# Diagonal weight matrices of a sparse graph layer: ScalarE copies with a per-row scale in place of VectorE products

## The edit

The product of the identity with the slot weights, one VectorE instruction for all slots of a segment, becomes one ScalarE copy of the 128x128 identity for each slot, with the slot's column of weights as a per-row scale. ScalarE makes the diagonals of the first four segments in one go, after it has copied the heavy rows' `s` and ahead of all gelus; a semaphore `light_put` tells it that the weights are final. For each later segment it makes them just ahead of the wait for the adds of that segment.

```diff
+            def diags(first, last):
+                for seg in range(first, last):
+                    for k in range(SLOTS_OF_SEG[seg]):
+                        ins = nc.scalar.activation(diag[:, FIRST_SLOT[seg] + k, :], ident[:, :], ACT.Copy,
+                                                   scale=top_w[:, seg, k:k + 1])
+                    ins.then_inc(diag_ready, 1)
+
             def slots(first, last):
                 for p in range(first, last):
                     seg, lo, hi = PIECES[p]
+                    if seg >= EARLY_DIAGS and lo == 0:
+                        diags(seg, seg + 1)
                     act.wait_ge(added, p + 1)
...
             prepare(0)
+            act.wait_ge(masks, 1)
+            act.wait_ge(signs_ready, TILES)
+            act.wait_ge(light_put, 1)
+            diags(0, EARLY_DIAGS)
             slots(0, EARLY)
...
-            def diags(first, last):
-                for seg in range(first, last):
-                    n = SLOTS_OF_SEG[seg]
-                    v.tensor_tensor(diag[:, FIRST_SLOT[seg]:FIRST_SLOT[seg] + n, :],
-                                    ident[:, :].unsqueeze(1).broadcast_to([P, n, P]),
-                                    top_w[:, seg, 0:n].unsqueeze(2).broadcast_to([P, n, P]),
-                                    ALU.mult).then_inc(diag_ready, 1)
-
...
             v.wait_ge(chunks_ready, 1)
-            diags(0, EARLY_DIAGS)
+            v.sem_inc(light_put, 1)
             adds(0, EARLY)
...
             for seg in range(EARLY_DIAGS, SEGS):
-                diags(seg, seg + 1)
                 adds(done, SEG_END[seg])
```

More of the change, by code:

```diff
@@ L246, in layer @@
         diag_ready = sem("diag_ready")
+        light_put = sem("light_put")
         summed = sem("summed")
```

## What the kernel has to compute

```python
s = x @ msg_w[:, :D].T
d = x @ msg_w[:, D:].T
messages = gelu(s[:, None, :] + d[None, :, :] + msg_b)
aggregated = einsum('ijd,ij->id', messages, adj)
new_feats = concatenate([x, aggregated], -1) @ upd_w.T + upd_b
h = gelu(new_feats) + x
out = layernorm(x + layernorm(h) * ln_w + ln_b)
```

## Baseline

| | before |
|---|---|
| median of 3 runs (lowest to highest) | 185.46 us (183.71 to 186.24) |
| profiled execution, its time / span | 183.78 us / 182.0 us |
| mean granted TensorE clock | 0.639 |
| VectorE busy | 151.2 us (83%) |
| GpSimd busy | 114.2 us (63%) |
| TensorE matmul busy | 104.8 us (58%) |
| ScalarE busy | 85.3 us (47%), 99 instructions |
| products of the diagonals, VectorE | 15.5 us in 15, 1.00 us each in the chain of waits (7 slots) |
| adds of `s`, VectorE | 15.6 us in 17, 1.00 us each in the chain of waits (7 slots) |

### One profiled run, no edit

One profiled execution on the slowest core, in us unless ns is written; L12 is line 12 of the kernel. 1 busy time (PEld: TensorE's weight loads), 2 busy tenths in 40 slices (PEclk: granted clock), 3 DMA queues, 4 the chain that ended last, 5 costly groups with the idle time before them and its releaser, 6 DMA issues.

```text
span 182.0 us, 1970 instructions
## 1 busy us (share of the span) xinstructions
PE 104.8 (58%) x442; PEld 67.2 (37%) x442; DVE 151.2 (83%) x394; ACT 85.3 (47%) x99; POOL 114.2 (63%) x109
## 2 busy tenths in 40 slices
PE   0899035000004699789899897479664992807420
PEld 0793013000004699411111111179664771705410
DVE  6599999999989999799999999799384866674642
ACT  2268443344300182778878876044415423526340
POOL 3005777777774887777777777787778778720000
PEclk9999755555555559955555555556998598555555
DMA  5979998322111501121211221210121131220000
GB/s 140 312 231 359 375 376 324 102 80 58 57 44 43 172 29 43 31 59 47 54 58 43 58 58 43 61 29 29 43 58 32 43 101 33 53 74 0 29 0 23
DMA packets 9902, 17.31 MB, mean 95 GB/s; under 512 B 2039, under 2 KB 6796, under 8 KB 9894
## 3 DMA queue, kind: packets, MB, share of 16 engines
q1 hardware_dynamic: 6154, 9.67, 15.1%
q0 software_dynamic: 3376, 7.32, 13.9%
q10 hardware_dynamic: 364, 0.23, 0.6%
HBM read 15.80 MB, written 1.41 MB: 95 GB/s over the span
## 4 chain that ended last, share of the span: by engine, by line
DVE 27%; ACT 16%; issue 7%; PE 5%; DVEq 1%; ACTq 0%
ACT msg L400 8%; DVE adj_sb L713 6%; DVE msg L685 6%; DVE g L723 6%; PE aggp L933 3%; ACT g L378 3%; DVE stats L738 2%; DVE y L758 1%; DVE y L772 1%; DVE y L766 1%; ACT sd L423 1%; PE work_ps L942 1%; DVE mv L740 1%; DVE d_rows L754 1%; ACT d_rows L416 1%
## 5 line engine op out<-in xcount | busy, mean ns | idle before, releaser
L325 POOL DMA_INDIRECT g<-d_table,top_j x101 | 111.3, 1102 | 43.3 <-issue 29.9
L933 PE MATMUL aggp<-adj_sb,g 128*128 128x128 f32 x202 | 33.9, 343 | 18.3 <-ACT g L378 18.3
L933 PEld LDWEIGHTS aggp<-adj_sb,g 128*128 128x128 f32 x202 | 32.2, 253 | 20.2 <-ACT g L378 20.2
L685 DVE SCALAR_TENSOR_TENSOR msg<-msg,work_ps 128x452 f32<-128x452 f32 (+1 forms) x66 | 36.9, 622 | 2.4 <-PE work_ps L906 1.2
L906 PE MATMUL work_ps<-part,sel 128*128 128x452 bf16 (+1 forms) x66 | 33.0, 539 | 5.3 <-DVE msg L685 3.9
L400 ACT ACTIVATE msg<-dT,sTh 128x1354 f32<-128x1354 f32 x22 | 31.2, 1424 | 7.4 <-DVE msg L685 7.3
L378 ACT ACTIVATE g<-g 128x896 f32<-128x896 f32 (+3 forms) x17 | 14.1, 836 | 29.7 <-DVE g L723 29.6
L359 ACT ACTIVATE msg<-adj_sb 128x1354 f32<-128x1354 f32 x11 | 14.6, 1330 | 18.2 <-DVE adj_sb L529 18.2
L906 PEld LDWEIGHTS work_ps<-part,sel 128*128 x66 | 6.8, 104 | 31.3 <-DVE msg L685 16.8
L535 DVE MAX8 top_w<-adj_sb 128x8 f32<-128x1356 f32 (+5 forms) x15 | 17.8, 1194 | 0.4
L543 DVE FIND_INDEX8 top_j<-top_w,adj_sb 128x8 uint32<-128x1356 f32 (+5 forms) x15 | 17.8, 1189 | 0.0
(11 more groups left out here) (126 smaller groups left out, 138.0 us busy)
## 6 DMA issues: line engine op xcount, KB each, us to landing
adj_sb<-in_adj_dram SPq DMA_DIRECT2D x10, 677.0 KB, 6.3
g<-d_table,top_j POOLq DMA_INDIRECT x101, 2.7
xt<-in_x_dram SPq DMA_DIRECT2D x2, 256.0 KB, 4.4
d_table<-d_rows SPq DMA_DIRECT2D x2, 256.0 KB, 2.4
adj_sb<-in_adj_dram SPq DMA_DIRECT2D x1, 391.4 KB
out_dram<-y SPq DMA_DIRECT2D x1, 256.0 KB
d_table<-d_rows SPq DMA_DIRECT2D x1, 192.0 KB, 2.7
out_dram<-y SPq DMA_DIRECT2D x1, 192.0 KB
```

The costliest lines, as they stand in the source:

```text
L325: pool.indirect_dma_start(g[:, FIRST_SLOT[seg] + k, :], None, table, bass.IndirectOffsetOnAxis(top_j[:, n:n + 1], 0)).then_inc(g_in[u], 16)
L685: v.scalar_tensor_tensor(msg[:, e, lo:hi], msg[:, e, lo:hi], 1.0, work(k)[:, 0:hi - lo], ALU.mult, ALU.mult, accum_out=sum3[:, k, bass.ds( ...
L933: ins = pe.matmul(aggp[:, t * P:(t + 1) * P], g[:, n, :], diag[:, n, :], start=False, stop=(k == hi - 1), skip_group_check=True)
```

## Expected

The prediction took the cost of one ScalarE copy to decide. Its terms, +6.3 + 2.4 - 3.0 = +5.7 us over 185.46, gave 191.2, taken as 190.7 us, range 186.0 to 195.0.

## On the chip

Slower: a run takes 4.5% more time than it did.

| | before | after |
|---|---|---|
| median (lowest to highest) | 185.0 us (183.71 to 186.24, 4 runs) | 193.59 us (192.6 to 195.57, 4 runs) |
| ratio | 1 | 1.0447, 95% interval 1.0327 to 1.0568 |
| profiled execution, its time / span | 183.78 / 182.0 us | 192.6 / 190.8 us |
| mean granted TensorE clock | 0.639 | 0.655 |
| VectorE busy | 151.2 us (83%) | 136.5 us (72%) |

The ratio is of the runs in the chip's fast state; the slowest of the four runs after, 195.57 us, was in the slow one.

What follows compares the result with a forecast made beforehand.

Steps and rivals of the forecast that it cites:

- Late start of the heavy-row stage: Early stage: 28 ScalarE copies before the first gelu delay TensorE's start from 64.03 to about 70.9 us; heavy-row stage +6.3 us.
- the forecast place: Early stage: ScalarE's 28 copies were to run from 62.4 to 70.0 us, before its first gelu.
- the 0.63 us of slack ahead of the broadcasts: TensorE going from the slots into the row broadcasts: 0.63 us of slack, subtracted from the 6.9 us delay.
- The price of a copy: Each ScalarE copy: estimated 0.27 us, so 1.9 us for seven against 1.03 us for one product.
- Behind the heavy rows: Stage behind the heavy rows: five segments cost 2.75 us each through ScalarE against 2.0; +2.4 us.
- Last segments: Last segments: products leave a VectorE chain, copies mostly hide except behind Gelu table loads; -3.0 us.
- The last nudge: Whole kernel: the summed 191.2 us lowered to 190.7, since the copies may overlap better.
- The way to the other side: Copy near 0.16 us: start 3.2 us late, middle gains 1.4, tail 3.9, end near 183.4 us; no separate chance given.

## Review

### Why the prediction was right, and where its terms were small

A slower kernel was forecast, for the reasons that the runs then showed, but too small a loss: 5.2 us over before, and 8.6 came.

The main cause of the loss is the block of 28 ScalarE copies ahead of the first gelu. It takes 8.28 us where four VectorE products took 4.10, and TensorE's slots, its self terms and then the whole heavy-row stage stand behind it in program order: the first row broadcast came at 82.90 us in place of 75.44. With these four products alone back on VectorE the kernel took 185.77 us, as much as the kernel before beside it, and with the other eleven alone back it took 193.7.

- **Late start of the heavy-row stage, forecast +6.3 us: the mechanism was right, the size was small.** It was +7.9. The copies began at the forecast place but took 0.292 us each and not 0.27 (0.6 us more in 28). TensorE's 56 slot matmuls took 9.00 us, against 8.31 before (0.7 more). In both kernels they began at a granted clock of 0.50 and ended at 1.00, and the mean was 0.71 in place of 0.77. The longer idle time ahead of them (9.30 us in place of 1.83) isn't shown to be why: with a constant as the scale they took 9.32 us after only 6.72 of idle. And the 0.63 us of slack ahead of the broadcasts took up only 0.24 of the delay, since 0.39 of it remained.
- **The price of a copy, estimated 0.27 us: the mis-sized term.** The row that it was built on, a 128x128 gelu with the next operation 0.16 us behind it, reads PSUM; it has a duration of 0.26 us. The copy of the same width from SBUF with a constant scale has 0.293, and 0.20 from start to start. The per-row operand adds 0.093 to that, as the 1424 and 1330 ns of two 1354-wide groups had suggested. The Trainium skill (ScalarE: Activation LUTs, What ACT_TABLE_LOAD costs) gives 186 ns + 0.833 ns for each element with immediate operands, 93 ns more for each per-partition pointer operand, and an overlap of 93 ns back to back. That makes an estimate of 293 and 386 ns for 128 elements, and the traces agree with 293 and 386.
- **Behind the heavy rows, forecast +2.4 us: right in kind.** It was +3.15. ScalarE took over the chain with 2.88 us for each segment; 2.75 had been forecast, and over five segments that makes 0.65 of the 0.75 us between the two.
- **Nothing was forecast for the update behind it: this step was missing.** TensorE waited 4.41 us there for the slower ScalarE, in place of 1.57, and its granted clock fell from 1.00 to 0.50. The update's eight matmuls then took 2.08 us in place of 1.16, +0.9 us. With the products of these segments back on VectorE they took 1.16.
- **Last segments, forecast -3.0 us: right.** It was -2.8. The products left a VectorE chain there. Of the five blocks of copies behind the update, the two right behind a load of the Gelu table (2.15 and 1.57 us) stood in the chain of waits, as forecast, and the other three hid where ScalarE waited for VectorE.
- **The last nudge, from 191.2 down to 190.7 because the copies might overlap better: wrong.** They overlap by 0.09 us, as other ScalarE operations do, and no more.
- **The way to the other side, a copy near 0.16 us and 183.4 us in all: excluded.** With a constant as the scale, so with diagonals that leave the weights out, a copy still costs 0.20 us, and the kernel took 186.59 us, level with before.

The measured 193.59 us lies 2.9 above the forecast and inside the range. The terms account for it: +6.3 became 7.9, +2.4 became 3.15, 0 became 0.9, -3.0 became -2.8, and an event ahead of all of them came 0.45 earlier in the one profiled span, which makes the 8.8 us between the two spans.

The work that left VectorE was worth nothing where it came first. With the copies, VectorE's adds ended at 61.7 us, all its work ahead of the heavy rows at 70.5, and it then waited 13 us for the first broadcast: it was not the engine that the stage waited for once ScalarE had the diagonals.

That the place of the copies matters beside their cost was shown by putting each segment's copies just ahead of its own gelu. The first broadcast then came at 78.89 us and the kernel took 188.53 us, 5.1 less with the same number of copies.

### What to carry to other kernels

One wide operation with broadcast operands is not the same work as many narrow ones with a per-row scale. Price the narrow one from rows with the same source memory and operand kinds, from start to start: here 7 copies cost 2.04 us against one product of 1.00. Before work goes to a less busy engine, look at what stands behind it in that engine's order, and put it where the engine waits anyway: in the last segments such copies gained 2.8 us, in a block ahead of everything they lost 7.9. Look just ahead of that place too: ScalarE waited 13.6 us right before the block, and for the last 4 of them the weights were already final. An estimate from those rows is that up to 4.3 us of the block might have run there, which was not tested.

### What the runs showed of the hardware

- A ScalarE operation with a per-row operand in SBUF costs 0.093 us more (386 against 293 ns at 128x128), and the extra is paid at every start: 0.292 us from start to start against 0.20.
- The 128x128 gelu that reads PSUM took 0.26 us where the copy from SBUF with a constant scale took 0.293. In the kernel before, copies and gelus from PSUM took the same at that width (0.265 and 0.268 us in the mean), and a 128x256 gelu took 0.383 us from PSUM and 0.404 from SBUF. So the source makes at least part of the difference, and the function none that these rows show.
- The same eight matmuls took 1.16 us after 1.57 us of idle and 2.08 after 4.41. The slot matmuls ahead of that idle ran at a granted clock of 1.00 (14 in 1.83 us, against 3.36 us at 0.51 later in the same kernel), the eight at 0.50. So the clock fell from 2.4 to 1.2 GHz by the end of the idle that the slower ScalarE had made; after 2.65 us of idle, with the products of these segments back on VectorE, it stayed at 1.00. A slower feeding engine can thus cost a second time in TensorE's clock.
- GpSimd's gather instructions took 1020 ns in the mean in place of 1102. In the kernel before many last 1.7 us while VectorE alternates products and adds, where others last 0.94; in the changed kernel two last 1.70 us beside VectorE's adds behind the heavy rows, and the next, beside no VectorE work, 0.94. That VectorE caused this was not tested by itself, and no gather was what the chain waited for in either kernel.
